# Three stages of one language-model tower: weight preparation, the fold of M and the weight mixing moved to other places in the order of work

**Profile.** One profiled execution on the slowest core, in us unless ns is written; L12 is line 12 of the kernel. 1 busy time (PEld: TensorE's weight loads), 2 busy tenths in 40 slices (PEclk: granted clock), 3 DMA queues, 4 the chain that ended last, 5 costly groups with the idle time before them and its releaser, 6 DMA issues.

```text
span 1176.5 us, 21589 instructions
## 1 busy us (share of the span) xinstructions
PE 1080.6 (92%) x6168; PEld 618.7 (53%) x6168; DVE 837.4 (71%) x1869; ACT 706.4 (60%) x961; POOL 535.5 (46%) x539
## 2 busy tenths in 40 slices
PE   1888778999999999999999999999998699999998
PEld 1687633344444344344444443433332489999998
DVE  4694487787877877878788778778776456666662
ACT  0464213767766767777677677767668455555552
POOL 7760533323514425335145144243013597777773
PEclk9899777999999999999999999999989899999999
DMA  7225463335344444444453444443321512222211
GB/s 197 82 68 155 114 205 108 98 114 148 117 124 123 117 135 126 121 140 122 123 152 117 121 128 127 108 131 100 97 61 39 165 54 81 80 80 80 80 55 41
DMA packets 111085, 130.42 MB, mean 111 GB/s; under 512 B 21167, under 2 KB 90542, under 8 KB 111035
## 3 DMA queue, kind: packets, MB, share of 16 engines
q1 hardware_dynamic: 107482, 123.12, 35.8%
q0 software_dynamic: 3072, 6.30, 1.9%
q10 hardware_dynamic: 480, 0.39, 0.2%
HBM read 79.78 MB, written 44.85 MB: 106 GB/s over the span
## 4 chain that ended last, share of the span: by engine, by line
PE 69%; DVE 15%; DMA 4%; issue 4%; SPq 3%; POOL 2%; ACT 2%; DVEq 0%; ACTq 0%; POOLq 0%
PE ps L1402 12%; PE ps L1359 11%; PE ps L1389 10%; PE ps L1713 9%; DVE mx L1238 9%; PE ps L1723 6%; PE ps L1343 4%; PE ps L1335 3%; PE ps L1725 3%; PE ps L1411 2%; SPq L704 2%; PE ps L682 1%; DMA recip_one<-recip_d 1%; PE ps L481 1%; PE ps L482 1%
## 5 line engine op out<-in xcount | busy, mean ns | idle before, releaser
L1238 DVE TENSOR_REDUCE mx<-ps 128x1 f32<-128x512 f32 x768 | 493.8, 685 | 139.9 <-PE ps L1359 137.4
L1091 ACT ACTIVATE wide<-ps 128x1024 f32<-128x1024 f32 x384 | 380.8, 1021 | 86.9 <-PE ps L1389 85.6
L1402 PE MATMUL ps<-wide,kaug 128*32 128x512 f32 x1536 | 197.5, 608 | 1.2 <-ACT o_one L1103 1.2
L1359 PE MATMUL ps<-k_even,q_even 96*128 96x512 bf16 x384 | 144.8, 402 | 13.7 <-DVE mx L1238 9.9
L1359 PE MATMUL ps<-wide 96*128 96x512 bf16 x384 | 139.6, 389 | 11.3 <-DVE mx L1238 6.5
L940 POOL TENSOR_TENSOR rest<-x,part 128x512 f32<-128x512 f32 x45 | 52.1, 1159 | 187.5 <-ACT part L1056 178.7
L1607 POOL TENSOR_TENSOR act_lo<-wide,act_hi 128x512 fp32r<-128x512 f32 x96 | 120.6, 1290 | 4.0 <-ACT act_hi L1642 3.9
L1639 ACT ACTIVATE wide<-ps,b 128x512 f32<-128x512 f32 x96 | 66.6, 694 | 92.8 <-PE ps L1713 92.7
L1389 PE MATMUL ps<-q_even,k_even 98*128 98x512 bf16 x384 | 115.3, 385 | 2.7 <-DMA q_even<-mrow 1.3
L1389 PE MATMUL ps<-wide 98*128 98x512 bf16 x384 | 113.3, 382 | 4.0 <-ACT wide L1091 3.5
L1723 PE MATMUL ps<-w1c,act_hi 128*128 128x384 f32 x384 | 110.9, 360 | 0.0
(11 more groups left out here) (197 smaller groups left out, 1711.9 us busy)
## 6 DMA issues: line engine op xcount, KB each, us to landing
wide<-parts_d SPq DMA_DIRECT2D x288, 64.0 KB, 2.8
parts_d<-part SPq DMA_DIRECT2D x45, 384.0 KB, 2.7
q_even<-parts_d SPq DMA_DIRECT2D x144, 64.0 KB, 2.6
k_even<-parts_d SPq DMA_DIRECT2D x138, 64.0 KB, 2.6
lnx_d<-wide SPq DMA_DIRECT2D x16, 384.0 KB, 4.9
h_d<-h SPq DMA_DIRECT2D x16, 384.0 KB, 2.9
y_d<-y SPq DMA_DIRECT2D x16, 384.0 KB, 2.8
recip_pair<-recip_d SPq DMA_DIRECT2D x16, 256.0 KB
```

Of the source, the lines that this page charges most:

```text
L1091: act.activation(E[:, u % 2, s % 4, :, :], ps[:, 2 * (s % 2):2 * (s % 2) + 2, :], ACT.Exp, scale=SCALE).then_inc(a_exp, 1)
L1238: dve.tensor_reduce(mx[:, k % NT, k // NT:k // NT + 1], ps[:, 4 + k % 2, :], AX_X, ALU.max, negate=True).then_inc(v_mx, 1)
L1359: pe.matmul(ps[:, 4 + k % 2, :], qs[par][0:ST, h, t * P:(t + 1) * P], ks[par][0:ST, h, :], start=True, stop=True).then_inc(t_mx, 1)
L1402: last = pe.matmul(ps[32 * j:32 * j + 32, 6, :], kaug[par][:, t, 4 * (u // 2) + j, :], E[:, u % 2, j, i, :], start=(t == 0), stop=(t == NT ...
```

**Old kernel.**

| | before |
|---|---|
| median of 3 runs | 1173.24 us |
| the profiled execution's own time | 1178.33 us |
| its span in the profile | 1176.5 us |
| mean granted TensorE clock | 0.967 |
| TensorE busy | 1080.6 us (92%) |
| VectorE busy | 837.4 us (71%) |
| ScalarE busy | 706.4 us (60%) |
| GpSimd busy | 535.5 us (46%) |

**Computes.**

```python
tok = wte[ids]                                     # [16, 512, 192]
Q, V = ln(tok, ln_w, ln_b) @ W_proj.T, tok @ W_val.T    # 8 heads of 64
upd = einsum('bhip,bhiq->hpq', Q[:, :, :-2], V[:, :, 2:]) / (16 * 510)
trace = 0.99 * trace0 + 0.1 * upd                  # over all batches
Q_addr = concat([0, Q[:, :, :-1]])                 # shifted by one token
h = einsum('bhsp,hpq->bhsq', Q_addr, trace) @ W_out.T

z = layernorm(h)
q, k, v = split(z @ w_qkv, 3)                      # 12 heads of 16
w = softmax(einsum('binh,bjnh->bijn', q, k) * 192 ** -0.5, axis=2)
h = h + einsum('bijn,bjnh->binh', w, k) @ w_out    # k serves as the value

W0, b0, W1, b1 = w_fc * C0, b_fc * c0b, w_proj * C1, b_proj * c1b
# C0, c0b, C1, c1b: sums of 9 masks, each scaled by alpha_e[i] * alpha_r[j]
h = h + gelu(layernorm(h) @ W0.T + b0) @ W1.T + b1  # 768 hidden
```

**Modification.** Four things move; the arithmetic stays the same.

- Token stage: the preparation of the token weights (two small matrix products and VectorE's scaling of `wp`, `t0`, `wqk_s` and the split of `wout`) moves from between rounds 2 and 3 of the token tiles to before the first statistics. Its four weights get their own semaphores and are loaded first.
- Warm-up: on TensorE the fold stands before h0's products of batch 0, the spread of the deviations after the first of three projections; the copy and split of the folded weights move ahead likewise.
- Mixing: steps 4, 5 and 6 go to the end of the token stage's VectorE work, 7 and 8 and the final products into the warm-up. GpSimd splits `w0` before its work of the last but one attention batch, and `w1` before that of the last one. SyncE loads `w0c` before it stores a part of the last batch's sums.
- Feed-forward: batch 1 is loaded during the last attention batch, into a room of its own (`first_in`, over `lx1`), and its sums, statistics and variances are computed on VectorE beside the last attention batch. Two waits of SyncE move or change with that (`t_pv`, `d_h0`, `d_y`), and `load_max(0, 0, 0)` goes behind `load_stacks(1, 1, 0, r)`.

```diff
 token_sync
-                for to, of in ((wp[0:C, :, :], wpT), (wv[:, :, :], wvT),
-                               (wpn[:, :, :], wpN), (wo[:, :, :], woT), (t0[:, :, :], t0T), (wqk_s[:, :, :], wqk),
-                               (wout_s[:, :, :], wout)):
+                for k, (to, of) in enumerate(((wp[0:C, :, :], wpT), (wqk_s[:, :, :], wqk), (t0[:, :, :], t0T),
+                                              (wout_s[:, :, :], wout))):
+                    sp.dma_start(to, of).then_inc(d_w[k], 16)
+                for to, of in ((wv[:, :, :], wvT), (wpn[:, :, :], wpN), (wo[:, :, :], woT)):
                     sp.dma_start(to, of).then_inc(d_const, 16)
 token_vector
                 mix_rooms(dve)
+                dve.wait_ge(v_ch, 6)
+                dve.wait_ge(d_ln, 32)
+                dve.tensor_copy(bcol[:, :, C:C + 1], lb[:, :].rearrange("p (c o) -> p c o", o=1)).then_inc(v_bcol, 1)
+                dve.wait_ge(d_w[0], 16)
+                dve.wait_ge(t_bw, 1)
...
                 pair(1, 1, 0, 1)
-                dve.wait_ge(v_ch, 6)
-                dve.wait_ge(d_ln, 32)
-                dve.wait_ge(d_const, 16 * 7)
-                dve.tensor_copy(bcol[:, :, C:C + 1], lb[:, :].rearrange("p (c o) -> p c o", o=1)).then_inc(v_bcol, 1)
-                dve.wait_ge(t_bw, 1)
...
                                          op0=ALU.mult, op1=ALU.add).then_inc(c_m, 1)
+                for ij in (4, 5, 6):
+                    mix(dve, ij)
 load_sums, ffn_sums
+            rooms = rooms or (hin[k], yin[k])
-            dve.tensor_tensor(hs[k], hin[k], yin[k], ALU.add).then_inc(f_h, 1)
+            dve.tensor_tensor(hs[k], rooms[0], rooms[1], ALU.add).then_inc(f_h, 1)
 attention_sync
-                store_sums(b, par, 1)
                 if last:
                     load_w0(sp)
+                store_sums(b, par, 1)
...
-            sp.wait_ge(d_h0, 16)
-            sp.wait_ge(d_y, 16)
+            sp.wait_ge(d_h0, 48)
+            sp.wait_ge(d_y, 48)
             load_sums(sp, 0, 0)
+            sp.wait_ge(t_pr, 3 * B)
+            sp.wait_ge(l_ll, 2 * B)
+            load_sums(sp, 1, 1, first_in)
             sequence(B - 1, 1, far=False, ahead=False, front=False, last=True)
-            sp.wait_ge(t_pv, 6 * B - 1)
             sp.wait_ge(d_h0, 16 * B)
-            load_sums(sp, 1, 1)
             load_sums(sp, 2, 0)
 attention_gpsimd
-            sequence(B - 2, 0, far=False, ahead=False, front=False)
-            ffn_deviations(pool, 0)
-            sequence(B - 1, 1, far=False, ahead=False, front=False)
             pool.wait_ge(v_mix, MIX_STEPS)
             pool.tensor_copy(w0_hi[:, :, :], w0[:, :, :]).then_inc(p_w0, 1)
...
             pool.wait_ge(p_w0, 2)
+            sequence(B - 2, 0, far=False, ahead=False, front=False)
             pool.wait_ge(t_qk, STEPS * (B - 1))
...
+            ffn_deviations(pool, 0)
+            sequence(B - 1, 1, far=False, ahead=False, front=False)
+            ffn_deviations(pool, 1)
 attention_vector
+            mix(dve, 7)
             dve.wait_ge(c_m, 9)
             for c, rows in enumerate((P, P // 2)):
                 dve.tensor_tensor(wqk_c[0:rows, 2 * c + 1, :], N_ps[0:rows, c, :],
                                   wqk_c[0:rows, 2 * c, :].bitcast(F32), ALU.subtract).then_inc(v_mw, 1)
+            for i in range(2):
+                norm(0, i)
...
             lnx_low(1)
+            mix(dve, 8)
             for i in range(2):
                 norm(1, i)
+            mix_end(dve)
             for k in range(16):
                 maxima(0, k)
...
             sequence(B - 2, 0, ahead=False, front=False)
-            for ij in (4, 5, 6):
-                mix(dve, ij)
             dve.wait_ge(t_kt, 2 * B)
             ffn_sums(dve, 0, 0)
...
             ffn_normalise(dve, 0, 0)
-            for ij in (7, 8):
-                mix(dve, ij)
-            mix_end(dve)
+            dve.wait_ge(t_pr, 3 * B)
+            ffn_sums(dve, 1, 1, first_in)
+            ffn_statistics(dve, 1, 1)
+            ffn_variances(dve, 1)
             ffn_low(dve, 0, 0)
 attention_tensor
+            token_fold(pe)
             pe.wait_ge(v_mw, 2)
             for i in range(2):
                 for t in range(2):
                     h0_tiles(0, 0, i, t, bank=2 + i)
-            token_fold(pe)
-            rstd_spread(0)
             pe.wait_ge(v_mw, 4)
             for c in range(3):
                 for k in range(2):
                     project(0, 0, c, k, bank=4 + c)
+                if c == 0:
+                    rstd_spread(0)
 feed-forward, VectorE
-            ffn_sums(dve, 1, 1)
-            ffn_statistics(dve, 1, 1)
-            ffn_variances(dve, 1)
+            ffn_normalise(dve, 1, 1)
             sums_reciprocals(dve, B - 1)
-            ffn_normalise(dve, 1, 1)
```

More of the change, by code:

```diff
@@ L249, in tower @@
             d_ln = sem("d_ln")
+            d_w = [sem(f"d_w{k}") for k in range(4)]
             v_st = sem("v_st")
@@ L371, in token_vector @@
                 mix_rooms(dve)
+                dve.wait_ge(v_ch, 6)
[3 more added lines that the diff above has]
+                dve.wait_ge(t_bw, 1)
+                for c in range(2):
+                    dve.tensor_scalar(wp[0:C, c, :], wp[0:C, c, :], lw[:, c:c + 1], None, ALU.mult).then_inc(v_wp, 1)
+                dve.tensor_copy(wp[C:C + 1, 1, :], ps[C:C + 1, 6, :]).then_inc(v_wp, 1)
+                dve.wait_ge(d_w[2], 16)
+                dve.tensor_scalar(t0[:, :, :], t0[:, :, :], DECAY, None, ALU.mult).then_inc(v_wp, 1)
+                dve.wait_ge(d_w[1], 16)
+                dve.wait_ge(t_bw, 2)
+                for c in range(2):
+                    dve.tensor_tensor(wqk_s[:, c, :], wqk_s[:, c, :], ps[0:C, 7, 0:2 * D], ALU.subtract).then_inc(v_wp, 1)
+                dve.wait_ge(d_w[3], 16)
+                for c in range(2):
+                    dve.tensor_copy(wout_c[:, 2 * c, :], wout_s[:, c, :]).then_inc(v_wo, 1)
+                dve.wait_ge(v_wo, 2)
+                for c in range(2):
+                    dve.tensor_tensor(wout_c[:, 2 * c + 1, :], wout_s[:, c, :], wout_c[:, 2 * c, :].bitcast(F32),
+                                      ALU.subtract).then_inc(v_wo, 1)
                 def statistics(r, k, it, i):
@@ L462, in token_vector @@
                                          op0=ALU.mult, op1=ALU.add).then_inc(c_m, 1)
+                for ij in (4, 5, 6):
+                    mix(dve, ij)
             def token_tensor(pe):
-                pe.wait_ge(v_ch, 6)
+                pe.wait_ge(v_bcol, 1)
+                pe.wait_ge(d_w[0], 16)
+                for c in range(2):
+                    last = pe.matmul(ps[0:C + 1, 6, :], bcol[:, c, :], wp[0:C, c, :], start=(c == 0), stop=(c == 1))
+                last.then_inc(t_bw, 1)
+                pe.wait_ge(d_w[1], 16)
+                for c in range(2):
+                    last = pe.matmul(ps[0:C, 7, 0:2 * D], mean[:, :], wqk_s[:, c, :], start=(c == 0), stop=(c == 1))
+                last.then_inc(t_bw, 1)
                 pe.matmul(G_ps[0], zero[:, 0:C], zero[:, :], start=True, stop=False).then_inc(t_G, 1)
@@ L486, in token_tensor @@
                 group(1, 1)
[L487 to L493, removed]
                 with pe.Fori(1, NG // 2) as it:
@@ L506, in token_tensor @@
                 last.then_inc(t_m, 1)
+                pe.wait_ge(d_const, 16 * 3)
                 pe.wait_ge(c_m, 4)
@@ L615, in over @@
             return nc.alloc_sbuf_tensor_at(name, shape, dt, offset=at)
+        first_room = over("first_in", [P, 2 * NT * D], F32, places["lx1"])
+        first_in = [tiles(first_room, 0), tiles(first_room, 1)]
         zc = [zc0, over("zc1", [P, 3, S], F32R, places["part0"])]
@@ L638, in tower, with load_sums, ffn_sums @@
         d_w0c, p_w0c, p_w1c = sem("d_w0c"), sem("p_w0c"), sem("p_w1c")
-        def load_sums(sp, n, k):
+        def load_sums(sp, n, k, rooms=None):
             wait(sp, f_h, n - 1)
-            for to, of in ((hin[k], h0_d), (yin[k], y_d)):
+            rooms = rooms or (hin[k], yin[k])
+            for to, of in ((rooms[0], h0_d), (rooms[1], y_d)):
                 sp.dma_start(to.rearrange("p t e -> p (t e)"),
                              of[bass.ds(n, 1), :, :].rearrange("o p m -> (o p) m")).then_inc(f_ld[k], 16)
-        def ffn_sums(dve, n, k):
+        def ffn_sums(dve, n, k, rooms=None):
+            rooms = rooms or (hin[k], yin[k])
             dve.wait_ge(f_ld[k], 16 * (n - k) + 32)
@@ L868, in attention_sync @@
                 store_part(1, r)
-            load_max(0, 0, 0)
             for k in range(4):
@@ L873, in attention_sync @@
                 load_stacks(1, 1, 0, r)
+            load_max(0, 0, 0)
             store_h0(2)
@@ L1146, in attention_scalar @@
             act.copy(MT, MT_ps).then_inc(c_m, 1)
+            act.wait_ge(t_m, 7)
+            act.copy(wqk_c[:, :, :].rearrange("p (c r) e -> p c r e", r=2)[:, :, 0, :], N_ps).then_inc(c_m, 1)
             for i in range(2):
@@ L1149, in attention_scalar @@
```

(7 more changed lines are left out.)

**Estimate beforehand.** The prediction saw the path in gathers (token stage), the warm-up and TensorE's waits before a TensorE-bound feed-forward stage. Gains of 2.5 + 1.5 - 1 + 8 = 11 us gave 1162 us, range 1156 to 1170.

**After the run.** The kernel now needs 1.0% less time.

The changed kernel takes 1161.5 us, the median of four runs (1160.22 to 1163.33), against 1173.51 us before (four runs, 1170.61 to 1175.31): a ratio of 0.9899, with a 95% interval of 0.9867 to 0.9931. A second set of six runs gave 1162.19 us and 0.9900 (0.9877 to 0.9924). The forecast was 1162 us.

The account below looks back on a forecast made before the run.

Parts of the forecast that it names:

- the step from attention to feed-forward: Between attention and feed-forward: TensorE's idle 3.52 us for split weights and 6.74 us for batch 2's sums go; 8 us gained.
- the gain reaches the end: Feed-forward stage behind the step: bound by TensorE, so the time gained before it shows in the total.
- new wait: At the step: the third batch, still to be summed, normalised and transposed, should show as a wait of about 2 us.
- The mixing in the warm-up: VectorE's mixing ahead of the first maxima: partly fills idle VectorE time and takes about 1 us back.
- the forecast's way to the other side: Warm-up mixing delays the maxima some 7 us, last batch's reciprocals hold TensorE as before: 1178 us; slower given 0.04.
- The token stage: Token stage: without the weight block VectorE waits only for the last gather, estimated at 85 us; about 2.5 us gained.
- The fold: Warm-up: fold ahead of h0's products, its copy and split running beside them; 1.5 us gained.

**Why the prediction was right, and where two of its terms were not.**

**The main cause** of the 12 us is the step from attention to feed-forward, as forecast: from the last attention batch's first exponential to the first up product of feed-forward batch 3 (counted from 0) it takes 93.66 us in the trace before and 80.86 after. A kernel with the weights mixed early and batch 1 loaded early, but token weights and fold as before, was 11.0 us faster, and its step took 80.60 us. The two waits are separate and add up: loading batch 1 sooner alone shortened the step by 7.0 us (timed 6.4 us faster), mixing and splitting sooner alone by 5.9 us (timed 3.3 us faster), both by 12.8 us. Everything behind the step lasts 201.85 us in either kernel, so the gain reaches the end, as the forecast said.

**The step was forecast at 8 us and is 12.8: the term was mis-sized.** The forecast took the two waits of TensorE by their length, 3.52 us for the split first weights and 6.74 us for batch 1, and subtracted 2 us for a new wait. Three things were wrong in it.

- The new wait was expected for the third batch's chain (sum, normalise, transpose). The trace shows 0.20 us. The chain starts behind the low part of batch 1, and so do batch 1's up products, which take 6.08 us meanwhile; starting both sooner opened no gap between them. A wait of 1.77 us came up elsewhere, for that low part itself.
- TensorE was granted 0.83 and then 0.60 of its full clock around the two waits, and 1.00 once they were gone: 25 up products went from 7.64 to 6.09 us, the transposes from 1.97 to 1.03, the next five products from 1.95 to 1.41. That is 3.0 us more. From the first up product of batch 0 to that of batch 1 the sum is 6.74 + 3.0 - 1.8 = 8.0 us, and 7.9 are measured (17.80 to 9.89 us).
- The wait for the weights is worth more than its 3.52 us. With late weights the first up product came 39.8 us after the last batch's first exponential, in the kernel before and in the one with only token weights and fold moved, although TensorE waited 3.52 us in the one and 4.74 in the other, and 40.8 us after it with only batch 1 loaded sooner (wait 5.78 us): the weights set the time, and how long TensorE waits depends on when it gets there. With the weights early it came after 35.0 us in four traces and 36.2 in a fifth. That is the other 4.9 us.

**The mixing in the warm-up was forecast at 1 us and costs more: the step that failed** is that it would partly fill VectorE's idle time. With step 8 and the final products of the mixing left out, the changed kernel took 1155.16 us against 1162.19, 7.0 us less. From the copy of G at the end of the token stage to the first exponential of attention it took 84.97 us against 88.54 and 90.70 in two traces with the mixing, 3.6 to 5.7 us; a kernel with only token weights and fold moved took 86.52, and against that it is 2.0 to 4.2. Another 2.6 and 3.2 us lie between batches 14 and 15 of attention in these traces (44.19 us against 46.78 and 47.41), a stretch that scatters as much between kernels without regard to the mixing. So the forecast's way to the other side, with the maxima delayed by some 7 us, was nearer in this half than its own 1 us.

The idle time was there and stayed there: 5.06 us where step 8 stands, without the mixing. What changed is the work beside it. With the fold ahead, step 8 runs while GpSimd splits the queries, and takes 6.1 us instead of 2.8: its first operation takes 1.40 us instead of 0.62, and six others 3.60 instead of 1.46. The final products, 3.4 us long, have only 1.87 us of idle time, and end at 145.6 us, 2.9 us after the first scores are there. TensorE waits 3.42 us for this and then goes on at the lower level of its clock: from the first maximum to the first exponential it takes 41.85 and 42.48 us at a mean of 0.50, against 40.84 at 0.57 without the mixing. With the token weights and the fold in their old places the same step 8 took 2.8 us and left a wait of 1.5 us behind it. That is a part at least of why the parts do not add up: token weights and fold alone gave 6.6 us, the rest alone 11.0, the whole 12. Whether the token weights or the fold bring GpSimd's work beside step 8 was not tried apart.

**The token stage was right.** Forecast were 2.5 us; the first pair of traces shows 2.2, and over four traces with the weight block inside the rounds (101.07 to 104.93 us to the end of the stage, mean 102.6) and four with it ahead (98.50 to 98.91, mean 98.7) it is 3.9. As forecast, the gathers set the pace: VectorE reads the last tiles at 84.86 us, estimated at 85, and all four new traces lie within 0.4 us.

**The fold brings less than the 1.5 us forecast.** Without warm-up mixing, G to the first exponential takes 87.50 and 85.64 us with h0 in front, 86.52 and 84.97 with the fold in front: 0.8 us, within the scatter of 2 us. With the fold in front, the chain to the first scores runs over GpSimd: the deviations that come through h0, a memset of 5.22 us, the split of the queries and the transfers behind it. The forecast did not name GpSimd there.

So the mechanism of the main term was right, but the sum came out by luck: nearly 5 us too little for the step, and some 1 to 5 us too little for the cost of the mixing, had opposite signs. Not settled is why token weights and fold alone gave 6.6 us where their stretches ahead of attention show 2 to 4 us: the rest would lie in the attention loop, whose scatter is larger.

**What to carry to other kernels.**

Work that is put into another engine's idle time has to be looked up in the order that the whole change makes, not in the old trace: here the gap was still there, 5.06 us, but another part of the same change had put GpSimd's work beside it, and a piece of work of 2.8 us took 6.1. A wait of TensorE is worth its length and what the products behind it lose at the lower clock; 3 us here on top of 10. Where two profiles differ by more than the medians, compare stretch by stretch with a third and fourth trace before a stretch without any changed instruction is explained.

**What the runs showed of the hardware.**

VectorE's `TENSOR_SCALAR` operations became longer while GpSimd worked on tiles in SBUF, the on-chip memory: one on 96x768 elements took 1.40 us instead of 0.62, six on 128x192 took 3.60 instead of 1.46. A second trace of the changed kernel has 1.40 and 3.48 us, and the kernel with only mixing and splits moved has 0.62 and 1.45 with GpSimd idle but for the first 0.2 us. The Trainium skill, page "SBUF — State Buffer", section "Who interferes with whom", says that `tensor_scalar` can enter a mode in which it takes a pair of ports shared with GpSimd, and that whoever comes second then waits for the whole instruction of the other. The lengthening agrees (1.40 against 0.62 us), and so do the ends: the two operations on 96x768 elements ended 0.42 us after the GpSimd operation beside each had ended (135.44 against 135.02 us, 136.33 against 135.91). The mode itself no trace here shows.

TensorE's granted clock fell to the lower of its two levels (1.2 GHz, 0.50) during the first maxima, where TensorE waits for VectorE between short products: it was 0.50 from 165 to 185 us with the mixing in the warm-up and without it. With the mixing, where a wait of 3.42 us stood ahead of the second group of scores, it was 0.50 already from 145 to 165 us (0.55 in a second trace, whose first maximum came 1.4 us later), against 0.59 without. In all eight traces the time from the first maximum to the first exponential goes with the mean clock of the 40 us behind the first maximum: 39.3 to 39.5 us at 0.66, 40.8 at 0.57, 41.9 and 42.5 at 0.50.

With the two weight products of the token stage done before 13 us, and TensorE idle behind them, it was 0.50 also from 20 to 25 us, where it was 1.00 in the kernel before; the copy of G came no later for it.
